# Routing by chunk, a tile plan inside the last layer, weights issued by expert, and tables from prefix sums

### What is the reference?

```python
N, E, D, L = (6250, 200000, 256, 3)
for i in range(L):
    agg = jax.ops.segment_sum(h[src], dst, num_segments=N) / deg
    z = agg @ Wl[i] + b[i] + h @ Wr[i]
    ...
    h = z
...
B, S, H, F, E, K = (8, 512, 256, 512, 16, 2)
gate_logits = x @ gate_w + gate_b
topk_vals, topk_idx = jax.lax.top_k(gate_logits, K)
topk_w = jax.nn.softmax(topk_vals, axis=-1)
h = jax.nn.relu(jnp.einsum('bsh,ehf->bsef', x, w1) + b1)
expert_out = jnp.einsum('bsef,efh->bseh', h, w2) + b2
sel = jnp.take_along_axis(expert_out, topk_idx[:, :, :, None], axis=2)
moe = jnp.sum(topk_w[..., None] * sel, axis=2)
y = x + moe
```

### Which lines change?

- Sort stage: the 23 tallies (each compares all 1,563 run ends with one step per partition and sums) become marks: one-hot rows and columns multiplied and summed on TensorE give a 128 x n table of marks, whose prefix sums over lanes (triangle) and columns (a scan) are the counts.
- Last layer: `route`, `places` and `send` run once for the four tiles of the chunk before, the last time for five; a segmented scan gives each tile its first place.
- `plan_stage` is gone: the tile list is made at the layer's end on 128 partitions and flipped by three matmuls.
- The expert weights are issued on GpSimd, three experts ahead; before, SyncE issued all sixteen in the plan stage.
- Count tile 48 has a buffer of its own, loaded by a transfer of its own, and the four slots are shorter.

```diff
-                for m in range(STEP_TILES):
-                    tally(m, mem.psum[:, 0:RUNS], m, ALU.is_lt, run_of)
-                dve.wait_ge(tallied, STEP_TILES)
+                for v, n in enumerate((STEP_TILES, BUCKET_TILES)):
+                    each = lambda k, w: digits[:, k, v, :].rearrange("p (c o) -> p c o", o=1).to_broadcast([P, BLOCKS, w])
+                    count = lambda w: mem.iota[:, 0:w].rearrange("p (o e) -> p o e", o=1).to_broadcast([P, BLOCKS, w])
+                    nc.vector.tensor_tensor(tile_hot[:, v, :, 0:n], count(n), each(1, n), ALU.is_equal)
+                    nc.vector.tensor_tensor(lane_hot[:, v], count(P), each(0, P), ALU.is_equal).then_inc(spread_ready, 1)
...
+                for v, n in enumerate((STEP_TILES, BUCKET_TILES)):
+                    dve.wait_ge(marks_ps, v + 1)
+                    nc.vector.tensor_copy(marks[:, v, 0:n], bank[4 + v][:, 0:n]).then_inc(marks_ready, 1)
+                before(0, STEP_TILES, run_of[:])
                 nc.vector.tensor_copy(run_i[:], run_of[:]).then_inc(runs_ready, 1)
...
+                    for c in range(BLOCKS):
+                        last = nc.tensor.matmul(bank[4 + v][:, 0:n], lane_hot[:, v, c, :], tile_hot[:, v, c, 0:n], start=(c == 0), stop=(c == BLOCKS - 1))
+                    last.then_inc(marks_ps, 1)
+                for v, n in enumerate((STEP_TILES, BUCKET_TILES)):
+                    pe.wait_ge(marks_ready, v + 1)
+                    nc.tensor.matmul(bank[6 + v][:, 0:n], mem.tri, marks[:, v, 0:n], start=True, stop=True)
+                    nc.tensor.matmul(bank[6 + v][:, n:2 * n], ones[:], marks[:, v, 0:n], start=True, stop=True).then_inc(prefix_ps, 1)
...
                         if n != 0:
-                            route(n, -1)
+                            route(chunk_before(n), 4)
                         for i in range(4):
                             finish(n, i)
                             add_mixed(n, i)
                             normalise(n, i)
-                            if not (n == 0 and i == 0):
-                                places(n, i - 1)
-                            if i < 3:
-                                route(n, i)
+                            if i == 0 and n != 0:
+                                places(chunk_before(n), 4)
...
-                    send(CHUNKS, -1, 3)
-                    send(CHUNKS, 0, 0)
+                    send(CHUNKS - 1, 5)
...
-                    places(CHUNKS, -1)
-                    route(CHUNKS, 0)
-                    places(CHUNKS, 0)
+                    route(CHUNKS - 1, 5)
+                    places(CHUNKS - 1, 5)
+                    tile_tables()
...
-def plan_stage(nc, mem, f):
-                for e in range(E):
-                    sp.dma_start(mem.w1[:, e, :, :], f["w1"][e].rearrange("(a p) f -> p a f", p=P)).then_inc(mem.w_in[e], 16)
-                    sp.dma_start(mem.w2[:, e, :, :], f["w2"][e].rearrange("(a p) f -> p a f", p=P)).then_inc(mem.w_in[e], 16)
...
-                for e in range(2):
+                def weights(e):
+                    pool.dma_start(mem.w1[:, e, :, :], f["w1"][e].rearrange("(a p) f -> p a f", p=P)).then_inc(w_in[e % 4], 16)
+                    pool.dma_start(mem.w2[:, e, :, :], f["w2"][e].rearrange("(a p) f -> p a f", p=P)).then_inc(w_in[e % 4], 16)
                     fill(e)
+
+                for e in range(3):
+                    weights(e)
                 for e in range(E):
-                    pool.wait_ge(filled[e % 2], 16 * (e // 2 + 1))
-                    if e + 2 < E:
-                        fill(e + 2)
-                    pool.wait_ge(mem.w_in[e], 32)
+                    pool.wait_ge(w_in[e % 4], 32 * (e // 4 + 1))
+                    pool.wait_ge(filled[e % 4], 16 * (e // 4 + 1))
                     pool.sem_inc(w_ready, 1)
+                    if e + 3 < E:
+                        weights(e + 3)
```

More of the change, by code:

```diff
@@ L475, in _ @@
                 pe.wait_ge(moved, 2)
[L476 to L484, removed]
+                for v, n in enumerate((STEP_TILES, BUCKET_TILES)):
+                    pe.wait_ge(spread_ready, v + 1)
+                    for c in range(BLOCKS):
[5 more added lines that the diff above has]
+                    nc.tensor.matmul(bank[6 + v][:, n:2 * n], ones[:], marks[:, v, 0:n], start=True, stop=True).then_inc(prefix_ps, 1)
                 first = 0
@@ L782, in _ @@
                 step1(nc.vector.tensor_tensor(spread[:, 0, :], spread[:, 1, :], mem.run_no, ALU.add))
[L783 to L786, removed]
@@ new lines, in before @@
+                def before(v, n, to):
+                    dve.wait_ge(prefix_ps, v + 1)
+                    step1(nc.vector.tensor_copy(totals[:, v, 0:n], bank[6 + v][:, n:2 * n]))
+                    step1(nc.vector.tensor_tensor_scan(carry[:, v, 0:n], ones[:, 0:n], totals[:, v, 0:n], 0.0, ALU.mult, ALU.add))
+                    step1(nc.vector.tensor_tensor(carry[:, v, 0:n], carry[:, v, 0:n], totals[:, v, 0:n], ALU.subtract))
+                    step1(nc.vector.tensor_tensor(to, bank[6 + v][:, 0:n], carry[:, v, 0:n], ALU.add))
@@ L803, in _ @@
-                dve.wait_ge(tallied, STEP_TILES + BUCKET_TILES)
-                dve.sem_inc(counted, 1)
+                before(1, BUCKET_TILES, ends)
+                dve.wait_ge(marks_ready, 2)
+                step1(nc.vector.tensor_tensor(ends, ends, marks[:, 1, 0:BUCKET_TILES], ALU.add))
                 def whole(amount, of, firsts):
@@ L1030, in gnn_layer @@
         parity = lambda n: (n if isinstance(n, int) else n[1]) % 2
+        chunk_before = lambda n: n - 1 if isinstance(n, int) else (n[0], n[1] - 1)
+        xn_slot = lambda n, i: 4 * parity(n) + i % 4
         routed = layer == LAYERS - 1
@@ L1100, in products @@
                                 continue
+                            if i == 3 and part == 0:
+                                pe.wait_ge(last_landed, chunk_count(n, 16, 16))
+                            cells = mem.slot_last[:] if i == 3 else mem.slot[b % SLOTS][:, i * CHUNK:(i + 1) * CHUNK]
                             for a in range(HALVES):
-                                last = nc.tensor.matmul(sums_of[parity(n)][a][:, :], form(rows[:, s, a * P:(a + 1) * P]),
-                                                        form(mem.slot[b % SLOTS][:, i * CHUNK:(i + 1) * CHUNK]), start=start, stop=stop)
+                                last = nc.tensor.matmul(sums_of[parity(n)][a][:, :], form(rows[:, s, a * P:(a + 1) * P]), form(cells), start=start, stop=stop)
                     last.then_inc(batch_done, 1)
@@ L1111, in flip @@
                     for a in range(HALVES):
-                        last = nc.tensor.transpose(flips[:, a * P:(a + 1) * P], own_rows[:, i % 2, a * P:(a + 1) * P], mem.ident)
+                        last = nc.tensor.transpose(flips[:, a * P:(a + 1) * P], own_rows[:, a * P:(a + 1) * P], mem.ident)
                     last.then_inc(flipped, 1)
@@ L1137, in flip_normal, with rank @@
                     for a in range(HALVES):
-                        last = nc.tensor.transpose(flips[:, a * P:(a + 1) * P], xn[:, i % 4, a * P:(a + 1) * P], mem.ident)
+                        last = nc.tensor.transpose(flips[:, a * P:(a + 1) * P], xn[:, xn_slot(n, i), a * P:(a + 1) * P], mem.ident)
                     last.then_inc(xn_flipped, 1)
                 def gate(n, i):
+                    slot = 4 if n == CHUNKS and i == 0 else i % 4
                     pe.wait_ge(xnT_ready, chunk_count(n, 4, i + 1))
                     for a in range(HALVES):
-                        last = nc.tensor.matmul(routes[:, 0:E], xnT[:, a * P:(a + 1) * P], gate_w[:, a, :], start=(a == 0), stop=(a == HALVES - 1))
+                        last = nc.tensor.matmul(routes[:, slot * E:(slot + 1) * E], xnT[:, a * P:(a + 1) * P], gate_w[:, a, :], start=(a == 0), stop=(a == HALVES - 1))
                     last.then_inc(logits_ps, 1)
[L1147 to L1152, removed]
+                def rank(n, tiles):
+                    w = E * 2 * tiles
+                    both = chosen[:].rearrange("p e m -> p (e m)")[:, 0:w]
+                    pe.wait_ge(chosen_ready, chunk_count(n, 1, 1))
+                    nc.tensor.matmul(routes[:, 5 * E:5 * E + w], tri[:], both, start=True, stop=True)
+                    nc.tensor.matmul(routes[:, 5 * E + w:5 * E + 2 * w], ones[:], both, start=True, stop=True).then_inc(ranks_ps, 1)
                 def between(n, i, k, first):
@@ L1158, in between @@
                         if routed and not first:
-                            if not (n == 0 and i == 1):
-                                pe.wait_ge(ranks_read, chunk_count(n, 4, i - 1))
+                            if i == 1 and n != 0:
+                                pe.wait_ge(ranks_read, chunk_count(n, 1, 0))
                             gate(n, i - 1)
@@ L1165, in between @@
                         project(n, i)
-                    if k == 2 and routed and not first:
```

(128 more changed lines are left out.)

166 lines of the change are left out of this document (54 added, 112 removed).

### What does the profiler show before the change?

One profiled execution on the slowest core, in us unless ns is written; L12 is line 12 of the kernel. 1 busy time (PEld: TensorE's weight loads), 2 busy tenths in 40 slices (PEclk: granted clock), 3 DMA queues, 4 the chain that ended last, 5 costly groups with the idle time before them and its releaser, 6 DMA issues. The chain is left out here.

```text
span 4322.6 us, 68019 instructions
## 1 busy us (share of the span) xinstructions
PE 3421.3 (79%) x15026; PEld 2532.4 (59%) x15028; DVE 2623.8 (61%) x7061; ACT 1077.9 (25%) x2364; POOL 433.5 (10%) x444
## 2 busy tenths in 40 slices
PE   0879517777666689999989999999999982999900
PEld 0555304444333278888878888878888861666600
DVE  7997889999987687777741111134444453444466
ACT  0431102478999800000000000000000000222222
POOL 1530010000000000000000000001111111000077
PEclk6987559999999899999999999999999986999955
DMA  2000001245555477777667777767777746222232
GB/s 89 1 1 30 30 17 64 102 184 222 239 241 241 195 235 240 243 239 241 222 233 247 246 242 246 248 232 257 259 259 259 253 152 215 64 64 64 63 95 91
DMA packets 213482, 741.94 MB, mean 172 GB/s; under 512 B 26438, under 2 KB 102881, under 8 KB 207075
## 3 DMA queue, kind: packets, MB, share of 16 engines
q1 hardware_dynamic: 165432, 547.79, 38.5%
q10 hardware_dynamic: 36396, 163.77, 9.3%
q0 software_dynamic: 11520, 28.90, 2.0%
HBM read 539.62 MB, written 200.74 MB: 171 GB/s over the span
## 5 line engine op out<-in xcount | busy, mean ns | idle before, releaser
L1102 PE MATMUL psum<-counts_slot,h_hi 128*128 128x512 f32 x3528 | 1139.3, 404 | 33.4 <-DMA counts_slot<-counts 33.4
L1102 PE MATMUL psum<-counts_slot,h_lo 128*128 128x512 f32 x3528 | 1094.2, 391 | 0.0
L932 PE MATMUL psum<-hot_col,hot_lane 128*128 128x512 bf16 x2208 | 582.9, 401 | 251.1 <-DVE hot_col L907 154.8
L1102 PEld LDWEIGHTS psum<-counts_slot,h_lo 128*128 128x128 f32 x3528 | 665.0, 189 | 143.3
L1102 PEld LDWEIGHTS psum<-counts_slot,h_hi 128*128 128x128 f32 x3528 | 648.9, 189 | 157.4 <-issue 35.9
L907 DVE TENSOR_SCALAR hot_col<-iota_h,step_cols 128x512 bf16<-128x512 f16 x2208 | 632.3, 453 | 0.0
L932 PEld LDWEIGHTS psum<-hot_col,hot_lane 128*128 128x128 bf16 x2208 | 308.6, 145 | 525.6 <-issue 454.3
L1351 DVE TENSOR_TENSOR bn_rows<-bn_rows,counts_slot 128x512 f32<-128x512 f32 (+1 forms) x624 | 412.6, 661 | 49.6 <-DVE bn_rows L1351 34.5
L1366 DVE TENSOR_TENSOR z<-psum,bn_rows 128x256 f32<-128x256 f32 x147 | 62.4, 425 | 621.2 <-PE psum L1131 620.0
L957 ACT COPY bucket_tiles<-psum 128x512 f32<-128x512 f32 (+1 forms) x637 | 360.7, 566 | 194.0 <-POOLq L943 173.9
L960 ACT COPY psum<-zeros 128x512 f32<-128x512 f32 x636 | 382.6, 602 | 0.1
(11 more groups left out here) (292 smaller groups left out, 3717.9 us busy)
## 6 DMA issues: line engine op xcount, KB each, us to landing
counts_slot<-counts SPq DMA_DIRECT2D x540, 768.0 KB, 4.2
counts<-bucket_tiles ACTq DMA_DIRECT2D x180, 768.0 KB, 3.3
counts_slot<-counts SPq DMA_DIRECT2D x36, 1024.0 KB, 4.9
w<-in_L_ffn_w SPq DMA_DIRECT2D x32, 512.0 KB, 10.1
slot_x<-slot_rows SPq DMA_DIRECT2D x113, 128.0 KB, 2.0
slot_out<-slot_y SPq DMA_DIRECT2D x113, 128.0 KB
counts<-bucket_tiles ACTq DMA_DIRECT2D x12, 1024.0 KB, 3.9
counts_slot<-counts_last SPq DMA_DIRECT2D x45, 192.0 KB, 2.4
```

What stands on the lines that cost most here:

```text
L932: nc.tensor.matmul(mem.psum[:, bass.ds(bank, CHUNK)], hot_lane[:, j, :, i], hot_col[:, j, i, :], start=False, stop=False, skip_group_check ...
L1102: last = nc.tensor.matmul(sums_of[parity(n)][a][:, :], form(rows[:, s, a * P:(a + 1) * P]), form(mem.slot[b % SLOTS][:, i * CHUNK:(i + 1) ...
```

### How long did it take before?

| | |
|---|---|
| median of 3 runs | 4323.37 us (4321.04 to 4324.9) |
| the profiled execution | 4324.38 us, its span 4322.6 us |
| TensorE busy | 3421.3 us (79%) |
| VectorE busy | 2623.8 us (61%) |
| GpSimd busy | 433.5 us (10%) |
| mean granted TensorE clock | 0.911 |

### What was expected?

It saw two serial stretches, the sort's end and the plan stage behind the layer, and a last layer bound by TensorE. Gains of 34 + 2 + 28 = 64 us of 4323.4 gave 4259 us, likely between 4243 and 4281.

### Faster or slower?

The edit saved 0.97% of the run time.

The changed kernel took 4281.58 us (median of 4 runs, 4276.06 to 4282.93), the kernel before 4322.2 us; the ratio is 0.9903 (95% interval 0.9886 to 0.992), about 41 us less. The profiled execution took 4282.93 us, its span is 4281.2 us.

What follows compares the result with a forecast made beforehand.

Steps and rivals of the forecast that it cites:

- The tables at the sort's end gain 34 us: End of sort: new path about 10.5 us, first gather moves from 628.73 to near 594.5, 34 us gained.
- The last layer gains 2 us from fewer rank matmuls: Last layer, TensorE always busy: fewer VectorE routing steps bring nothing, some forty fewer rank matmuls about 2 us.
- Ten scatters at the end make the expert stage open 11 us later: Layer's end on GpSimd: ten grouped scatters at 1.3 to 1.9 us each; expert stage opens near 3602.
- The first hidden tile comes 21 us behind the opening: Expert stage: nine transfers, about 12 us, then load and first product; first hidden tile near 3623, 28 us gained.
- The later experts' weights arrive behind compute: Expert stage: later experts' weights arrive while tiles compute; no time was put on it.
- The rival that was named: Last layer: chunk routing delays TensorE 6 us in twelve chunks, 72 us, giving 4331 us; held unlikely, slower 0.02.

### Why the prediction fell short in size

The forecast was 4259 us, 64 us less than before, with 4281 us as the upper end; measured were 4281.58 us, 41 us less, at that end and just past it. The direction and the largest term were right. Step by step:

- *The tables at the sort's end gain 34 us.* Right, and a little low: from the numbers of the run ends to the first gather it fell from 46.25 to 8.68 us, 37.6 us less. The new path that was put at 10.5 us took 7.2 (588.76 to 595.98). This is the main cause of the measured outcome: with these tables alone in the old kernel it took 4289.33 us beside 4325.72, 36.4 us less, and their lead reaches the end nearly whole, as the first gather waited for this path alone. The forecast read the old stretch as VectorE's alone, with 23 tallies ahead of the gathers. In fact VectorE waited 9.2 us of it for TensorE's sums, and only 18 tallies stood ahead of the first gather; the stretch was taken as a whole, so the sum did not suffer.
- *The last layer gains 2 us from fewer rank matmuls.* The chunks gained that much, and the layer's end lost more. Of 98 rank matmuls 24 are left, 74 fewer and not some forty. From the first to the last of the twelve copies of a chunk's sums it took 611.4 us in place of 614.2; in four profiles of the new layer it is 610.2 to 611.4, and with the tables alone and the old layer 614.2 again. But from the last copy to the layer's last product it took 42.7 us in place of 37.7; in the four profiles of the new layer it is 42.5 to 44.2, with the tables alone 39.3. There GpSimd has eight scatters in a row ahead of the next tile's inverse root, VectorE waited 4.1 us for it, and TensorE waited 12.3 us for VectorE's rows where it had waited 8.6. That these waits make all of the loss is not shown. In all the layer's products took 701.3 us in place of 699.0.
- *Ten scatters at the end make the expert stage open 11 us later.* Right: from the last product to the first weight transfer it is 11.3 us more (54.2 in place of 42.9). The last scatters begin some 25 us behind that product in both kernels and take 13.6 us in place of 3.4.
- *The first hidden tile comes 21 us behind the opening.* Measured were 25.3 us, where the old plan and loads took 60.3. The tile's load was issued 11.3 us behind the opening, about as forecast, but landed in 6.3 us in place of 2.6, with the memory engines moving 367 to 379 GB/s; some 4 us of the forecast went there. The weights of the later experts are not needed for that: with them held back the first load took 6.3 us too.
- *The later experts' weights arrive behind compute.* This is the step that failed: the forecast put nothing on it, and it cost 11.8 us. The weights did arrive in time, but while they crossed, the memory engines moved 372 to 385 GB/s, a 128 KB store landed in 6.2 to 6.9 us in place of 1.7 and a load in 5.1 to 6.8 in place of 2.0. The kernel has one result buffer, so five tiles took 5.4 to 7.5 us in place of 4.1, and the ten tiles behind the first 51.97 us in place of 40.2. With the weights held back to every fourth tile the ten took 40.87 us, though the tiles behind them gave 6.1 us of that back. With a second result buffer and the weights as they were they took 49.24, because then the loads bound; so the cause is the full memory engines, and not the one buffer alone.

The Trainium skill, in "DMA: Bandwidth & Descriptors", section "Issuing engines are not separate DMA queues", says that transfers started by ScalarE, SyncE or GpSimd "will ultimately run on the same 16 DMA engines and interleave with each other". The trace agrees: with weights issued by GpSimd in flight, SyncE's stores took over 6 us in place of 1.7.

The sum in the profile: forecast 34 (sort's end) + 2 (layer) - 11 (scatters) + 39 (the old 60 us from opening to first hidden tile against 21) = 64; measured 31.7 - 1.1 - 11.3 + 35.1 - 11.8 (ten tiles) - 1.2 (behind them) = 41.4. The first of these is 37.6 less 5.9 us by which the sort itself ended later; the same kernel's sort ended 4.6 us earlier in another execution, so that part can't be put down to the change. The -1.1 is all from the first gather to the layer's last product.

The rival that was named, TensorE waiting 6 us in each chunk for the routing of four tiles on VectorE, did not come: the chunks' period became shorter. One wait of that size, 6.2 us, stands behind the last chunk. Open stays why the granted clock falls earlier in some executions, and what makes the rest of the gain with the weights held back.

### What carries over to other kernels?

A transfer that is issued early enough to arrive in time still has a price: ask which small loads and stores, with how many buffers, share the memory engines while it runs. Spreading a bulk load over the compute lowers that price but does not remove it; here it won back 4 to 5 of the 11.8 us. Work on a path for which everything else waits, like those tallies, pays back almost fully when it is shortened (36.4 us of 37.6 here); routing steps taken off VectorE beside a busy TensorE went with a gain of 2.8 us over eleven chunks, and that may be the fewer matmuls'. Gathering small issues into one group moves them: the next urgent small operation of that engine, and the stage's end, stand behind all of them.

### What did the runs show of the hardware?

The same instructions of the attention were granted the upper TensorE clock until about 408.6 us in one execution and until about 390.8 us in another. These times are worked out from the clock of the 10 us windows, 0.93 and 0.54, on the assumption of one fall in each. TensorE was busy 7.65 of 10 us in the window of the one fall and 8.16 of 10 us in the window before the other. The sort that runs beside the attention ended between 579.6 and 588.3 us in six profiled executions, and its steps lay within 0.6 us of each other in all six until 280 us. A difference of some 5 us between two single profiles of such a kernel by itself says nothing about the change. And 128 KB transfers beside bulk loads, at 372 to 385 GB/s in all, took about three to four times as long as in the later tiles (6.2 to 6.9 against 1.7 us for a store, 5.1 to 6.8 against 2.0 us for a load).
